# Five token tiles by slots and three dense, with the dense tiles routed one by one

## The diff under test

Five tiles go by slots, in groups of three and two, and three are dense, each a group of its own (five groups for three). The dense tiles get buffers for each tile in place of two that rotate; room comes from buffers that are free by then. The dense tile 5 uses the bank pair that the slots use, so its experts wait for the slots. In the last batch GpSimd takes six of the 13 low parts of probabilities in place of five. The four strings change from about the last batch on: on TensorE the first x comes ahead of the last W, and seven of the twelve F follow the last c.

```diff
+LAST_SLOT_FRONT = 5
-BY_SLOT = 6
+BY_SLOT = 5
-GROUPS = ((0, 4), (4, 6), (6, 8))
+GROUPS = ((0, 3), (3, 5), (5, 6), (6, 7), (7, 8))
...
 PE_PROGRAM = [
...
-     "sswKmmsswwmKwKmwswKmwwKsswKmmsswwmKmsswwmKsmswKmmsswwmKmmsswKmmsswwmKmsswmwmsKmssmwwmwmwswmswmswmswm"
-     "swmswmZmswwwwsAswwsAsOssOswswwswswwsswswsswswssswwwwwwswswHsHssJswwVATwwwwwwJOVTSSHPPJWVTPA2POoWSA2H"
-     "OoJhVlTPPhHlWSA2JoVTPPOhWS2AHloJPVTPOhWSA2lHOoJcVPTPWS2HohJlVPThPlWc2SoPhPlWF2xFoxgxgxhglgcFFFFFF", 1),
+     "sswKmmsswwmKwKmwswKmwwKsswKmmsswwmKmsswwmKsmswKmmsswwmKmmsswKmmsswwmKmsswmwmsKmssmwwmwwmswsmwmswsmwm"
+     "swsmwmZmswwwwsAswwsAsOssOswswwswsswwsssswwwwwwswswHsHssJsswwswVsswwTwwAJwwwwVTOSSPHPWJAV2TPPOoWSA2H"
+     "OohJlVTPPHhWlJAV2TSOoSPPWhPlA2POWcoHJAV2OTHholJHVSThJlVSTPcPSWPP2Wo2PPoxWhlxgchxg2lxgocgFFhFlFFcFFFF"
+     "FFF", 1),
...
 DVE_PROGRAM = [
...
-     "mKmmKmKmKKKmmvKmmKmKmamKmmmKmmKmmmKmmmmKmmmmmmmZvpppaXXDDGGpppNNLpLTpvaTXDGMMNUUMMLUUTWXDxGWdNMMgLUn"
-     "xUdXTgDGnNWLMMUUTxdgnXDGWNMMLUxUdTgnXDGWNMMUL1xUdT3gXDGWNMMnLxUdUgTn1W3MxMdUgUnWqxdgqnqq13yyyyfyffyf"
-     "yfyf", 1),
+     "mKmmKmKmKKKmmvKmmKmKmamKmmmKmmKmmmKmmmmKmmmmmmmZpvXaDXGDGpppNNLLTpppTvaXDGMMUUNMMULUWTXDxGdWgNMMnLUU"
+     "xXdDTGgNnLWTMMUxUdMgMUnUWXDG1NX3xLdWgDGTnNXDGLxNdgTnLMMUUT1MM3UUMMWUUWxdgxndWqg1nq3q1qx3dgnyyy1yfy3f"
+     "fyfyfyyyyy", 1),
...
-GPS_CHUNKS, LAST_GPS = list(range(NCH)), [3, 4, 5, 9, 10]
+GPS_CHUNKS, LAST_GPS = list(range(NCH)), [1, 2, 3, 7, 8, 9]
...
             def experts(t, pair):
 
-                n, m = t % LANES, t % FRONTS
+                d, m = t - BY_SLOT, t % FRONTS
+                if m == 2:
+                    pe.wait_ge(ev["sL"], E // 2)
+                if m == 2 and pair == 1:
+                    pe.wait_ge(ev["sy"], E // 2)
                 pe.wait_ge(ev["h2L"], t - BY_SLOT + 1)
...
                 if p == 0:
-                    pe.wait_ge(ev["att2"], BY_SLOT)
+                    pe.wait_ge(ev["att2"], LAST_SLOT_FRONT + 1)
                 pe.wait_ge(x_loaded[p], 16)
...
-                nc.vector.scalar_tensor_tensor(y[n], f_bank[t % FRONTS][pair % 2][:, a * D:(a + 1) * D], wgt[:, t - BY_SLOT, e:e + 1],
-                                               y[n] if e else x2[n], ALU.mult, ALU.add).then_inc(ev["y"], 1)
+                nc.vector.scalar_tensor_tensor(y[d], f_bank[t % FRONTS][pair % 2][:, a * D:(a + 1) * D], wgt[:, d, e:e + 1],
+                                               y[d] if e else x2_kept[t], ALU.mult, ALU.add).then_inc(ev["y"], 1)
```

More of the change, by code:

```diff
@@ L116 @@
     ("KmmsswKmmsswwmKmmwKwwwwsKmKwssKsswwKmmsswwmKmmsswKwwmssKmmsswKmmsswwmKmmsswwmKmsswmKmswmwKmmsswwmKmm"
-     "sswKmmsswwmKwKmwswKmwwKsswKmmsswwmKmsswwmKsmswKmmsswwmKmmsswKmmsswwmKmsswmwmsKmssmwwmwmwswmswmswmswm"
-     "swmswmZmswwwwsAswwsAsOssOswswwswswwsswswsswswssswwwwwwswswHsHssJswwVATwwwwwwJOVTSSHPPJWVTPA2POoWSA2H"
-     "OoJhVlTPPhHlWSA2JoVTPPOhWS2AHloJPVTPOhWSA2lHOoJcVPTPWS2HohJlVPThPlWc2SoPhPlWF2xFoxgxgxhglgcFFFFFF", 1),
+     "sswKmmsswwmKwKmwswKmwwKsswKmmsswwmKmsswwmKsmswKmmsswwmKmmsswKmmsswwmKmsswmwmsKmssmwwmwwmswsmwmswsmwm"
+     "swsmwmZmswwwwsAswwsAsOssOswswwswsswwsssswwwwwwswswHsHssJsswwwswVsswwTwwAJwwwwVTOSSPHPWJAV2TPPOoWSA2H"
+     "OohJlVTPPHhWlJAV2TSOoSPPWhPlA2POWcoHJAV2OTHholJHVSThJlVSTPcPSWPP2Wo2PPoxWhlxgchxg2lxgocgFFhFlFFcFFFF"
+     "FFF", 1),
 ]
@@ L124 @@
     ("eKeeKeeKeeKeeKRKeKRKeeKeeKeeKeeKeeKeeKeeKeeKeKeegeeKeeKeeKRKeKRKeeKeKeeKeeeKeeKeeKeeKeeK", 5),
-    ("eKeeKeeKeeKeeKRKeKRKeeKeeKeeKeeKeeKeeKeeKeeKeKeeKeeKeeKeKeRKeKRKeeeeKKeeKeeKeeKeeKeeKeeeZKeeeeeeeReR"
-     "eeeAeeAeeeeeeeeeeeeeeeeeHeeHeeATBVVTBEHEPPEEVA2TPPBA2HEEfVTPPfBHiiA2EEVTPPBf2AHiEEPVTPBfA2iHElEVTPPB"
-     "2HfEEiVTfPPiBl2EEPhfPi2xxyxyxhfyily", 1),
+    ("eKeeKeeKeeKeeKRKeKRKeeKeeKeeKeeKeeKeeKeeKeeKeKeeKeeKeeKeKeRKeKRKeeeeKKeeKeeKeeKeeKeeKeeeZKeeeeeeeeRR"
+     "eeeAeeAeeeeeeeeeeeeeHeeHeeeeeeTBAVVTBEEPHPEEAV2TPPBA2HEfEiVTPPHfBiAV2TBEEPPEfEPiA2PlHAV2THfBiHVTfBEi"
+     "EVlTPBPEEPP2EE2PPxhfixlyhfxy2ixlyyhfil", 1),
 ]
@@ L142 @@
     ("ppppccccpppppppqppppppcppppcpppcpcp", 4),
-    ("ppppccccpppppppppppppcppppcpppcpcpppppccccppppppppppppppppppppppppppbbbppprrppbZbbtbrbttIIIItrRtRrRt"
-     "rRtrsRrssstRssRYRYgggggg", 1),
+    ("ppppccccpppppppppppppcppppcpppcpcpppppccccppppppppppppppppppppppppppbbppprrpppZbtttbrbbbbIIIItrRtrRR"
+     "trssRrstrtRssRYRYRgYgggg", 1),
 ]
@@ L305, in build @@
         f_x, f_rows = [carve(D, keys_rooms) for _ in lanes], [carve(D, keys_rooms) for _ in lanes]
-        f_high, f_low, b_high, b_low = ([carve(D // 2, first) for _ in lanes] for first in (keys_rooms, keys_rooms, 0, 0))
+        f_high, f_low = ([carve(D // 2, keys_rooms) for _ in lanes] for _ in range(2))
+        dense = range(TILES - BY_SLOT)
+        b_high, b_low = ([carve(D // 2) for _ in dense] for _ in range(2))
         sc, kbd_flat = ([carve(4 * D) for _ in lanes] for _ in range(2))
@@ L309, in build @@
         sqT = [carve(D) for _ in lanes]
-        a2, res, x2, h2, y = ([carve(D) for _ in lanes] for _ in range(5))
+        a2, res, h2 = ([carve(D) for _ in lanes] for _ in range(3))
+        y = [carve(D) for _ in dense]
         late_rooms = [flat3(kstack[1]).bitcast(f32), vstack[1][:, :, :, :].rearrange("p c h n -> p (c h n)").bitcast(f32)]
@@ L331, in build @@
         pT = [a.rearrange("p (h n) -> p h n", h=HP) for a in kbd_flat]
-        late_rooms += [prob[n][:, :] for n in range(2)]
-        late_used += [0, 0]
+        late_rooms += [prob[n][:, :] for n in range(3)]
+        late_used += [0, 0, 0]
         h2_kept = [carve_late(D, 2 + n // 4) for n in range(BY_SLOT)]
@@ L336, in build @@
         group_of = lambda t: next(g for g, (a, b) in enumerate(GROUPS) if a <= t < b)
-        x2_kept = [carve_late(D) for _ in range(BY_SLOT)]
+        x2_kept = [carve_late(D) for _ in range(BY_SLOT)] + [carve_late(D, 4) for _ in dense]
         back = [kbd_flat[2][:, n * D:(n + 1) * D] for n in range(4)] + [sc[2][:, 1, n * D:(n + 1) * D] for n in range(2)]
@@ L344, in build @@
         zeros = att_all[:, (TILES - 1) * D:TILES * D]
-        x2_of = lambda t: x2_kept[t] if t < BY_SLOT else x2[t % LANES]
+        x2_of = lambda t: x2_kept[t]
         def lane_tiles(name, shape):
@@ L355, in build @@
         lg, ex, eq, keep, spare_row = (carve_late(TILES * E, 3).rearrange("p (t e) -> p t e", e=E) for _ in range(5))
-        wgt = carve_late(LANES * E, 3).rearrange("p (t e) -> p t e", e=E)
+        wgt = carve_late(len(dense) * E, 3).rearrange("p (t e) -> p t e", e=E)
         mask = sb("mask", [P, TILES, E], bf16)
@@ L517, in _ @@
             for n in lanes:
-                sp.wait_ge(scattered[n], 16 * (BY_SLOT // LANES))
+                sp.wait_ge(scattered[n], 16 * len(range(n, BY_SLOT, LANES)))
             for p in range(E // 2):
@@ L531, in _ @@
                 sp.wait_ge(ev["y"], E * (t - BY_SLOT + 1))
-                sp.dma_start(out[t * P:t * P + P, :], y[t % LANES]).then_inc(out_sent, 16)
+                sp.dma_start(out[t * P:t * P + P, :], y[t - BY_SLOT]).then_inc(out_sent, 16)
             sp.wait_ge(out_sent, 16 * TILES)
@@ L678, in low_rows @@
                 pool.wait_ge(ev["h2H"], t - BY_SLOT + 1)
-                nc.gpsimd.tensor_tensor(flat3(b_low[n]), flat3(b_T[n]), flat3(b_high[n]), ALU.subtract).then_inc(ev["h2L"], 1)
+                d = t - BY_SLOT
+                nc.gpsimd.tensor_tensor(flat3(b_low[d]), flat3(b_T[n]), flat3(b_high[d]), ALU.subtract).then_inc(ev["h2L"], 1)
             def rows_to_slots(t):
@@ L1009, in self_columns @@
                         pe.wait_ge(ev["keep"], g + 1)
-                        pe.wait_ge(ev["slot_part"], SLOT_PARTS * g + 1)
+                        if b <= BY_SLOT:
+                            pe.wait_ge(ev["slot_part"], SLOT_PARTS * g + 1)
                 transposes(b_bank[n][0], a2[t % FRONTS], "att2T_ps")
@@ L1052, in experts @@
                 cols = slice(2 * pair * D, 2 * (pair + 1) * D)
-                product3(f_bank[m][pair % 2], b_high[n], b_low[n], lambda k: high(we_sb[k][:, cols]),
+                product3(f_bank[m][pair % 2], b_high[d], b_low[d], lambda k: high(we_sb[k][:, cols]),
                          lambda k: we_low[k][:, cols],
@@ L1342, in _ @@
                     t = next(tiles["h"])
-                    columns(b_high[t % LANES], b_bank[t % LANES][0], "h2T_ps", "h2H", t)
+                    columns(b_high[t - BY_SLOT], b_bank[t % LANES][0], "h2T_ps", "h2H", t)
                 if letter == "f":
@@ L1671, in weights @@
                 dve.wait_ge(ev["gate"], g + 1)
-                nc.vector.tensor_tensor(wgt, keep[:, a:b, :], by_tile(gate, a, b), ALU.mult).then_inc(ev["wgt"], 1)
+                nc.vector.tensor_tensor(wgt[:, a - BY_SLOT:b - BY_SLOT, :], keep[:, a:b, :], by_tile(gate, a, b), ALU.mult).then_inc(ev["wgt"], 1)
             def add_experts(t, pair):
-                n = t % LANES
+                d = t - BY_SLOT
                 dve.wait_ge(ev["e_ps"], 4 * (t - BY_SLOT) + pair + 1)
```

## What the kernel has to compute

```python
x = x + xattn(layernorm(x), ctx_1024, ctx_1024, ...)   # 16 heads of 16, 1601 keys
x = x + attn(layernorm(x), ...)                        # 16 heads of 16, 64 keys, rotary
x = x + ffn(layernorm(x), wg, W, b)

def ffn(x, wg, W, b):                                  # T = 1024 rows, E = 8, C = 128
    logits = xt @ wg
    probs = softmax(logits, axis=-1)
    idx = argmax(probs, axis=-1)
    mask = one_hot(idx, E)
    locations = cumsum(mask, axis=0) - mask
    mask = mask * (locations < C)
    gate = sum(probs * mask, axis=-1)
    loc_s = sum(locations * mask, axis=-1)
    dispatch = mask[:, :, None] * one_hot(loc_s, C)[:, None, :]
    combine = gate[:, None, None] * dispatch
    exp_in = einsum('tec,th->ech', dispatch, xt)
    exp_out = einsum('ech,efh->ecf', exp_in, W) + b[:, None, :]
    return einsum('tec,ecf->tf', combine, exp_out)
```

## Baseline

| part | value |
|---|---|
| profiled execution, its own time | 724.36 us |
| its span in the trace | 722.2 us |
| PE busy over the span | 679.1 us (94%) |
| DVE / ACT / POOL busy | 540.3 / 449.9 / 557.2 us |
| granted TensorE clock, mean | 0.991 |
| 640 to 660 us: PE busy | 9.39 of each 10 us, clock 1.00 |
| 710 to 720 us: PE busy | 5.00, then 2.16 of 5 us each |

### Its profile

The page is one execution under the profiler, slowest core; times in us unless marked ns, Lnnn a source line. Parts: engine busy times, 40 slices in busy tenths (PEclk is TensorE's granted clock), DMA queues, the critical chain, the costliest instruction groups (busy, mean ns, idle before and its releaser), DMA issues.

```text
span 722.2 us, 21443 instructions
## 1 busy us (share of the span) xinstructions
PE 679.1 (94%) x8591; PEld 514.8 (71%) x8647; DVE 540.3 (75%) x1110; ACT 449.9 (62%) x881; POOL 557.2 (77%) x378
## 2 busy tenths in 40 slices
PE   4889999999999999999999999999999998898796
PEld 2547776868776878687868786878686886676573
DVE  5598778868877887788768776877686978777636
ACT  2436765766666667666766666666666786666430
POOL 7986997999698969896989698869885789622313
PEclk9999999999999999999999999999999999999889
DMA  9486054444754354445444445454444330000124
GB/s 312 126 228 187 21 131 144 113 134 94 221 135 147 90 155 108 146 95 157 107 146 100 147 104 153 100 150 105 148 96 108 87 119 2 1 1 9 52 74 131
DMA packets 45658, 84.57 MB, mean 117 GB/s; under 512 B 8525, under 2 KB 28405, under 8 KB 45557
## 3 DMA queue, kind: packets, MB, share of 16 engines
q1 hardware_dynamic: 43848, 80.26, 40.7%
q0 software_dynamic: 1008, 2.40, 1.1%
q10 hardware_dynamic: 704, 0.55, 0.3%
HBM read 37.02 MB, written 6.82 MB: 61 GB/s over the span
## 4 chain that ended last, share of the span: by engine, by line
PE 79%; POOL 6%; issue 5%; DVE 5%; ACT 2%; DMA 2%; SPq 0%; POOLq 0%; DVEq 0%; ACTq 0%
PE ps_kv L799 17%; PE ps_kv L790 16%; PE ps_out L874 11%; PE ps_score L850 11%; PE ps_front L822 11%; POOL plow L622 3%; POOL clow L565 1%; PE ps_score L898 1%; PE ps_out L890 1%; PE ps_kv L898 1%; DVE klow L1458 1%; DVE maxes L1475 1%; PE ps_front L831 1%; PE ps_front L898 1%; DMA kstack<-khigh 1%
## 5 line engine op out<-in xcount | busy, mean ns | idle before, releaser
L622 POOL TENSOR_TENSOR plow<-prob 128x1024 bf16<-128x1024 f32 (+1 forms) x200 | 376.2, 1901 | 63.2 <-ACT prob L1213 60.7
L1475 DVE TENSOR_REDUCE maxes<-ps_front 128x1 f32<-128x512 f32 (+1 forms) x416 | 268.3, 665 | 70.7 <-PE ps_front L822 68.8
L1213 ACT ACTIVATE prob<-ps_score 128x512 f32<-128x512 f32 (+1 forms) x416 | 231.7, 595 | 48.1 <-PE ps_out L874 29.9
L850 PE MATMUL ps_score<-qstack,kstack 98*128 98x128 bf16 (+1 forms) x1664 | 140.1, 219 | 0.9 <-ACT prob L1213 0.7
L874 PE MATMUL ps_out<-vstack,prob 128*128 128x65 bf16 (+1 forms) x1664 | 137.9, 194 | 1.0 <-POOL plow L622 0.6
L850 PEld LDWEIGHTS ps_score<-qstack,kstack 98*128 98x128 bf16 (+1 forms) x1664 | 111.1, 98 | 38.6 <-ACT prob L1213 1.6
L874 PE MATMUL ps_out<-vstack,plow 128*128 128x65 bf16 (+1 forms) x1664 | 137.0, 192 | 0.0
L822 PE MATMUL ps_front<-kstack,qstack 96*128 96x512 bf16 (+1 forms) x512 | 135.7, 333 | 1.0 <-DMA kstack<-khigh 0.6
L874 PEld LDWEIGHTS ps_out<-vstack,prob 128*128 128x128 bf16 (+1 forms) x1664 | 118.5, 97 | 2.8 <-POOL plow L622 1.5
L874 PEld LDWEIGHTS ps_out<-vstack,plow 128*128 128x128 bf16 (+1 forms) x1664 | 112.7, 98 | 3.5
L1191 ACT ACTIVATE khigh<-ps_kv,bcol 128x512 bf16<-128x512 f32 (+1 forms) x123 | 72.9, 594 | 63.1 <-PE ps_kv L790 62.1
(11 more groups left out here) (277 smaller groups left out, 844.6 us busy)
## 6 DMA issues: line engine op xcount, KB each, us to landing
kstack<-khigh SPq DMA_DIRECT2D x256, 100.1 KB, 2.2
cbuf<-in_ctxT SPq DMA_DIRECT2D x15, 1601.0 KB, 7.7
kstack<-klow SPq DMA_DIRECT2D x128, 100.1 KB, 2.2
qstack<-q_blocks SPq DMA_DIRECT2D x48, 64.0 KB, 2.7
q_blocks<-qbd SPq DMA_DIRECT2D x16, 128.0 KB, 2.0
cbuf<-in_weT SPq DMA_DIRECT2D x2, 1024.0 KB, 7.2
slot_x<-att_all SPq DMA_DIRECT2D x1, 1024.0 KB, 10.5
vstack<-slot_x SPq DMA_DIRECT2D x4, 256.0 KB, 3.5
```

Source lines behind the costliest of these rows:

```text
L622: nc.gpsimd.tensor_tensor(plow[slot][0:n, :], prob[slot][0:n, :], p_high(slot, 0, HP * P)[0:n], ALU.subtract).then_inc(plow_gps, 1)
L850: mm = nc.tensor.matmul(ps_score[0:nn, h % NSB, j * P:(j + 1) * P], kstack[par][0:98, hp, n0:n0 + nn], qstack[par][0:98, q_at(hp), :], sta ...
L1213: nc.scalar.activation(prob[slot][0:nn, e * 512:e * 512 + 512], ps_score[0:nn, h % NSB, :], ACT.Exp)\
L1475: nc.vector.reduce_max(maxes[:, hp:hp + len(unit), n], ps[:, 0:len(unit) * nn].rearrange("p (h k) -> p h k", k=nn), AX.X).then_inc(m_free, 1)
```

## A guess before measuring

The dense and slot paths were taken to end almost together, so both had to come earlier. Minus 5.5 us up to the last W plus 4.2 us behind it gave minus 1.3, so 724.3 us, range 718.5 to 729.0.

## Measured

Change in run time: -0.23%.

The changed kernel took 723.87 us (median of 17 runs, 719.10 to 725.49), the kernel before 725.12 us beside it (17 runs, 722.78 to 727.42). The ratio is 0.9977, with a 95% interval of 0.9967 to 0.9988: 0.2% faster. Both profiled executions have a span of 722.2 us, so their traces show where time was moved rather than the gain itself.

A forecast was written before the change was run, and what follows sets the result against it.

The forecast's parts named there:

- four more F cost 4.2 us net: Behind the last W: four more F take 6.2 us of TensorE, partly filling a 2.05 us standstill, net plus 4.2 us.
- five F stand ahead of the last routing: On TensorE behind the last W: five F, not two, precede the last routing and fill part of a 2.05 us hole.
- the slot path leaves the end: At the kernel's end: the slot path loses a scatter, gather and addition and leaves the waits; alone worth 0.4 us at most.
- the last W comes 5.5 us sooner, out of 5.0 us of idle time and 2.4 us of slow clock ahead of it: Ahead of the last W: the new order recovers 5.5 of 7.4 us on TensorE, moving its end from 690.22 to about 684.7.
- The way to the other side: Ahead of the last W: only 1 us recovered, the last tile's chain staying as long; dense path 3.2 us later, 729 us.

## Looking back

### Why the prediction came out near, and which of its steps did not hold

The forecast was 724.3 us, a gain of 1.3 us; the kernel gained 1.25 us by the medians. That the sum is so near is partly luck. Its two terms were minus 5.5 us up to the end of the last W (the last weighing of self-attention values) and plus 4.2 us from there to the end; the two profiles show minus 3.4 and plus 3.3, and the reason given for the second does not hold.

**The main cause.** The new order of the engines' steps (with six low parts on GpSimd in place of five) brings the last W forward, and the third dense tile gives most of that back. In the two traces the stretch from the last of the maxima of cross-attention to the end of the last W fell from 107.3 to 103.9 us, minus 3.4; from there to the last addition of either path it grew from 28.9 to 33.2 us, plus 4.3; and from the last addition to the end it fell from 3.1 to 2.1 us. That is about nothing, as the equal spans of 722.2 us say; over 17 runs each, 1.25 us are left. With five tiles by slots and three dense, but the order of before, the kernel took 730.08 us, 0.8% more than the kernel before (interval 0.6 to 1.0%): its last W came 110.0 us behind the maxima, 6.1 us later than in the changed kernel, and it is 6.2 us slower. So the order makes the gain, and the split by itself costs.

What is left of the gain goes with TensorE's clock, whose mean is known for each run. At 0.991, eight runs of the changed kernel took 723.9 to 725.5 us, and fourteen of the kernel before, taken beside the experiments (where its median was 724.3 us), 723.0 to 725.2 us: no difference. But five of the changed kernel's 17 runs had 0.995 or 1.000 and took 719.1 to 722.0 us, while none of 33 runs of the kernel before had more than 0.993. This sets runs side by side; no experiment isolates it.

**Step: four more F cost 4.2 us net.** An F multiplies all rows of a dense tile by two experts; four were to take 6.2 us of TensorE, less a standstill of 2.05 us ahead of an F that they would fill. From W to the last addition the stretch grew by 4.3 us, but not for that reason. With 5.4 us of the new tile's matmuls left out, and all waits and additions kept, it shrank by 1.3 us only, from 33.2 to 31.9 (the kernel took 721.46 us). The last tile's own chain (second product, sum, norm, logits, routing) and VectorE's additions run beside those F and end almost as late: the last count of the routing came 2.4 us sooner, and a wait of 1.47 us for additions then stood where 0.85 had been. The standstill was also not filled but cut to 0.85 us.

**Step: five F stand ahead of the last routing.** This held. With the three dense tiles routed as one group only two can, and the kernel took 729.23 us: TensorE stood still for 2.2 us ahead of the last count and for 2.8 us ahead of the third F.

**Step: the slot path leaves the end.** This held: its last addition ended at 712.66 us, 7.5 us ahead of the dense one's; before, the two were 0.4 us apart. What the forecast missed is the 1.0 us less behind the last addition. The likely reason is that the slot tiles' stores now go out earlier (the DMA share of 715 to 720 us is 0.54 before and 0.04 after); no run isolated that.

**Step: the last W comes 5.5 us sooner, out of 5.0 us of idle time and 2.4 us of slow clock ahead of it.** This is the step that failed. In the changed kernel's profile W came 3.4 us sooner. TensorE's idle time on the whole way from the maxima fell from 13.6 to 10.7 us, so 2.9 us were recovered, against the 5.0 us that the forecast counted in 660 to 670 and 680 to 690 us. The clock at the old place, 680 to 690 us, is 1.00 in place of 0.67, but the slow clock was not recovered, it moved. Around 600 us TensorE now waits twice for normalised rows, 1.00 and 0.90 us (before once, 1.04 us, with the clock at 1.00), and at 639 us it waits 0.84 us ahead of the third W, which before followed without a wait; at these places its granted clock was 0.54, 0.60 and 0.66 in stretches of 4 us. The cost can be read from a kernel with the same TensorE program up to the last W, whose clock stayed at 1.00 (behind W, part of one dense tile's matmuls was left out): it was busy for 88.8 us on that way, the changed kernel for 93.2 us. So the slow phases took 4.3 us of TensorE's time, where the forecast had hoped to get 2.4 us back. With 42 needless matmuls put into waits from 600 to 640 us the clock stayed at 1.00, the stretch to the last W was 100.3 us, and the kernel took 720.58 us, 3.3 us less than the changed one by the medians (2.5 us when each is set against the kernel before beside it). The 7.0 us between 107.3 and 100.3 us are not the order's alone: an estimate from busy time and clock in steps of 2 us puts some 4 us of slow clock into the 107.3 us of the kernel before.

The Trainium skill, "TensorE: Matmul & The Clock Gate", Part 1, says that "the default state is throttled, and activity releases the throttle", with half and full speed as the two states, and that the point of the change varies from run to run. The traces agree: stretches inside a slow phase show 0.50 (1.2 GHz), others 1.00 (2.4 GHz), mixed values stand at their edges, and three profiles with the same TensorE program up to W had the slow phases or not.

**The way to the other side** was an order that recovers only 1 us ahead of W, which was to end at 729 us. The split with the order of before is near that case, and its last W came even later than before the change: 730.1 us.

**What stays open.** The kernel before also has a slow phase in its profile (678 to 692 us, with a break), and its waits were not filled; so how the two kernels compare with the clock held up in both was not measured. Six tiles by slots with the new order came late ahead of W as well (743.0 us), so the order has no clean price without the split.

### What to carry to other kernels

A reordering that removes waits at one place and makes others elsewhere has to be priced by TensorE's granted clock in both places: here two short slow phases took 4.3 us, more than three times what the whole change gained. Where TensorE must wait a microsecond anyway, needless matmuls into a free bank can be worth trying; here they gave 2.5 to 3.3 us. And before work is called bound by the engine that is busy all the time, leave some of that work out: here 5.4 us of matmuls, with TensorE busy without a gap from 690 to 705 us, were worth 1.3 us of their stretch.

### What the runs showed of the hardware

The same TensorE instructions up to the last W took 99.9, 103.1 and 103.9 us in three profiles. The first had the clock at 1.00 throughout; the others had two slow phases each, behind waits of which none was longer than 1.24 us, and the first kernel had waits of up to 1.24 us at the same steps.

The spread of the changed kernel's runs goes with the mean granted clock: 723.9 to 725.5 us at 0.991 (eight runs), 722.7 to 723.9 at 0.993 (four), 721.6 to 722.0 at 0.995 (four) and 719.1 at 1.000 (one). With the waits filled, six runs at 0.998 or 1.000 took 719.0 to 720.8 us. So the 6 us between two executions of the changed kernel go with the clock, and its fastest run is about what the filled kernel takes each time.
